# Cross-attention of a decoder layer: scores in four 64x64 array tiles, and transposes and value matmuls of a tile in separate groups

## The diff under test

The scores now contract over 64 rows, the eight heads of one half: `kbd` keeps only the eight heads that share the row half, and each of the four matmuls has its own quarter of the array (row half by heads, column half by sequence). `kbd` has half the columns. The value matmuls of a tile come in one group after the scores, ahead of the projections; the eight transposes come in one group later in the slot. The transpose of `attn`, which stood amid the pairs, comes after that group. The projection of the next group's values and its eviction by VectorE move within the slots in which a group ends and the next begins. The number of matmuls and transposes stays as it was.

```diff
--- before.py
+++ after.py
@@ -598,6 +598,7 @@
             return ctx.enter_context(nc.semaphore("b_" + name))
 
         PAIRS = HX // 2
+        HALF = HX // 2
         DV = DX + 1
         SCALE = float(DX) ** -0.5
 
@@ -606,7 +607,7 @@
 
         qT = sb("qT", [P, 2, GROUP])
         kT = sb("kT", [P, GROUP])
-        kbd = sb("kbd", [P, 2, GB, HX, SEQ])
+        kbd = sb("kbd", [P, 2, GB, HALF, SEQ])
         vbd = sb("vbd", [P, 2, GB, PAIRS, 2, DV])
         masked = sb("masked", [P, GT, SEQ])
         limit = sb("limit", [P, 2, GT, SEQ])
@@ -682,7 +683,6 @@
 
         S_BANK, O_BANK, T0, T1, M_BANK, W_BANK = 0, 2, 4, 5, 6, 7
         XT_COL, AT_COL, WO_COL, LG_COL = 0, P, 0, P
-        HALF = HX // 2
         BODY = 2 * GT
 
         with nc.Block() as block:
@@ -740,7 +740,7 @@
                         sp.wait_ge(s_mm, (g - 1) * GT)
                     for h in range(HX):
                         rows = slice(h * DX, (h + 1) * DX)
-                        sp.dma_start(kbd[rows, e, :, h, :],
+                        sp.dma_start(kbd[rows, e, :, h % HALF, :],
                                      kT[rows, :].rearrange("p (s k) -> p s k", s=GB)
                                      ).then_inc(s_k[e], 16)
 
@@ -865,21 +865,55 @@
                         pe.wait_ge(s_k[k // GT], 16 * HX * (it + 1))
                     if past(t, 1):
                         pe.wait_ge(min_d, t)
+                        pe.sem_inc(carry_d, 1)
                     for half in range(2):
+                        heads = slice(half * HALF * DX, (half + 1) * HALF * DX)
                         for b in range(2):
                             seq = 2 * (k % GT) + b
                             last = mm(banks[SEQ * b:SEQ * b + SEQ, S_BANK + half, :],
-                                      qT[:, k // GT, seq * SEQ:(seq + 1) * SEQ],
-                                      kbd[:, k // GT, seq, half * HALF:(half + 1) * HALF
-                                          ].rearrange("p h k -> p (h k)"),
+                                      qT[heads, k // GT, seq * SEQ:(seq + 1) * SEQ],
+                                      kbd[heads, k // GT, seq].rearrange("p h k -> p (h k)"),
                                       start=True, stop=True)
                     last.then_inc(s_mm, 1)
+
+                def values(t, it, k):
+                    pe.wait_ge(pt_ev, 2 * (t - 2))
+                    pe.wait_ge(v_ev, group(it, k if turns(t, k) else k - 3) + 1)
+                    if past(t, 5):
+                        pe.wait_ge(an_d, t - 4)
+                    if places(t, k, 1):
+                        pe.wait_ge(rt_ev, it - 1)
+                    for j in range(PAIRS):
+                        for b in range(2):
+                            col = j * 2 * DV
+                            last = mm(banks[SEQ * b:SEQ * b + SEQ, O_BANK + (k - 3) % 2,
+                                            col:col + 2 * DV],
+                                      probT[:, (k - 3) % 2, j, SEQ * b:SEQ * b + SEQ],
+                                      vbd[:, (k - 3) // GT % 2, 2 * ((k - 3) % GT) + b, j
+                                          ].rearrange("p h d -> p (h d)"),
+                                      start=True, stop=True)
+                    last.then_inc(av_mm, 1)
+
+                def turn_probabilities(t, it, k):
+                    pe.wait_ge(exp_d, t - 1)
+                    if there(t, 3):
+                        pe.wait_ge(pt_ev, 2 * (t - 2))
+                    if feeds(t, k, 0):
+                        pe.wait_ge(q_ev, group(it, k) + 2)
+                        pe.wait_ge(k_ev, group(it, k) + 2)
+                    for j in range(PAIRS):
+                        last = nc.tensor.transpose(
+                            banks[:, T0 + j // 4, (j % 4) * P:(j % 4 + 1) * P],
+                            prob[:, (k - 2) % 4, 2 * j:2 * j + 2, :].rearrange(
+                                "p h k -> p (h k)"), ident[:])
+                        if j % 4 == 3:
+                            last.then_inc(tp_mm, 1)
 
                 def slot(t, it, k):
                     if there(t, 0):
                         scores(t, it, k)
                     if there(t, 3):
-                        pe.wait_ge(pt_ev, 2 * (t - 2))
+                        values(t, it, k)
                     if feeds(t, k, 0):
                         project_qk(group(it, k) + 1, 1 - k // GT, it + k // GT)
                     if there(t, 5):
@@ -896,44 +930,18 @@
                             pe.wait_ge(at_ev, t - 4)
                         nc.tensor.transpose(banks[:, M_BANK, XT_COL:XT_COL + P],
                                             xn[:, k % 2, :], ident[:]).then_inc(xt_mm, 1)
-                    for j in range(PAIRS):
-                        if there(t, 2):
-                            if j == 0:
-                                pe.wait_ge(exp_d, t - 1)
-                                if feeds(t, k, 0):
-                                    pe.wait_ge(q_ev, group(it, k) + 2)
-                                    pe.wait_ge(k_ev, group(it, k) + 2)
-                            last = nc.tensor.transpose(
-                                banks[:, T0 + j // 4, (j % 4) * P:(j % 4 + 1) * P],
-                                prob[:, (k - 2) % 4, 2 * j:2 * j + 2, :].rearrange(
-                                    "p h k -> p (h k)"), ident[:])
-                            if j % 4 == 3:
-                                last.then_inc(tp_mm, 1)
-                        if there(t, 3):
-                            if j == 0:
-                                pe.wait_ge(v_ev, group(it, k - 3) + 1)
-                                if past(t, 5):
-                                    pe.wait_ge(an_d, t - 4)
-                                if turns(t, k):
-                                    pe.wait_ge(v_ev, group(it, k) + 1)
-                                if places(t, k, 1):
-                                    pe.wait_ge(rt_ev, it - 1)
-                            for b in range(2):
-                                col = j * 2 * DV
-                                last = mm(banks[SEQ * b:SEQ * b + SEQ, O_BANK + (k - 3) % 2,
-                                                col:col + 2 * DV],
-                                          probT[:, (k - 3) % 2, j, SEQ * b:SEQ * b + SEQ],
-                                          vbd[:, (k - 3) // GT % 2, 2 * ((k - 3) % GT) + b, j
-                                              ].rearrange("p h d -> p (h d)"),
-                                          start=True, stop=True)
-                            if j == PAIRS - 1:
-                                last.then_inc(av_mm, 1)
-                        if j == PAIRS // 2 and there(t, 4):
+                    if there(t, 2):
+                        turn_probabilities(t, it, k)
+                    if there(t, 4):
+                        pe.wait_ge(an_d, t - 3)
+                        if there(t, 6):
+                            pe.wait_ge(xt_ev, t - 5)
+                        nc.tensor.transpose(banks[:, M_BANK, AT_COL:AT_COL + P],
+                                            attn[:, k % 2, :], ident[:]).then_inc(at_mm, 1)
+                    if feeds(t, k, 3):
+                        if there(t, 4):
                             pe.wait_ge(an_d, t - 3)
-                            if there(t, 6):
-                                pe.wait_ge(xt_ev, t - 5)
-                            nc.tensor.transpose(banks[:, M_BANK, AT_COL:AT_COL + P],
-                                                attn[:, k % 2, :], ident[:]).then_inc(at_mm, 1)
+                        project_v(1 - k // GT, O_BANK + k % 2)
                     if there(t, 6):
                         pe.wait_ge(xt_ev, t - 5)
                         if there(t, 5):
@@ -949,10 +957,6 @@
                                       weights[:], onehot[:].rearrange("p e t -> p (e t)"),
                                       start=True, stop=True)
                         last.then_inc(rt_mm, 1)
-                    if feeds(t, k, 3):
-                        if there(t, 4):
-                            pe.wait_ge(an_d, t - 3)
-                        project_v(1 - k // GT, O_BANK + k % 2)
 
                 project_qk(0, 0, 0)
                 project_v(0, O_BANK)
@@ -1241,8 +1245,8 @@
                             limit[:, k // GT, k % GT, None, :].to_broadcast([P, HX, SEQ]),
                             ALU.min).then_inc(min_d, 1)
                     route(t, it, k, 1)
-                    if turns(t, k):
-                        values_ev(group(it, k), k // GT, O_BANK + (k - 1) % 2)
+                    if feeds(t, k, 3):
+                        values_ev(group(it, k) + 1, 1 - k // GT, O_BANK + k % 2)
                     if there(t, 5):
                         dve.wait_ge(wo_mm, t - 4)
                         if (k - 5) % GT == 0:
```

## The computation

```python
# one decoder layer: 128 sequences x 64 tokens x 128 features
x = layernorm(x + linear_attention(x))
x = layernorm(x + cross_attention(x, ctx_1024))      # the part that changes
x = layernorm(x + routed_experts(x))                 # 8 experts, the top one of each token

def cross_attention(q, k, v, mask, wq, bq, wk, bk, wv, bv, wo, bo):   # k = v = ctx_1024
    NUM_HEAD, DK = 16, 8
    Q = (q @ wq + bq).reshape(b, s, NUM_HEAD, DK).transpose(0, 2, 1, 3)
    K = (k @ wk + bk).reshape(b, -1, NUM_HEAD, DK).transpose(0, 2, 1, 3)
    V = (v @ wv + bv).reshape(b, -1, NUM_HEAD, DK).transpose(0, 2, 1, 3)
    score = einsum('bhqd,bhkd->bhqk', Q, K) / sqrt(DK)
    attn = softmax(where(mask, -1e9, score), axis=-1)
    x = einsum('bhqk,bhkd->bhqd', attn, V)
    return x.transpose(0, 2, 1, 3).reshape(b, s, NUM_HEAD * DK) @ wo + bo
```

## Baseline

| measure | value |
|---|---|
| time, median of 3 runs | 1155.07 us (1149.05 to 1191.19) |
| the profiled execution, own time | 1151.38 us |
| its span | 1149.6 us |
| TensorE matmul (PE) busy | 1016.6 us, 88% |
| TensorE weight load (PEld) busy | 619.6 us, 54% |
| VectorE (DVE) busy | 704.0 us, 61% |
| ScalarE (ACT) busy | 512.5 us, 45% |
| GpSimd (POOL) busy | 441.1 us, 38% |
| PE busy in 450 to 600 us, in 600 to 750 us | 147.50 us, 146.23 us |
| granted TensorE clock in these two stretches | 0.81, 0.88 of full speed |
| DVE busy in these two stretches | 80.43 us, 86.99 us |

### One profiled run, no edit

How to read it: one execution, slowest core, us unless ns; L and a number is a source line. 1 busy time by engine, 2 the same in 40 slices (tenths; PEclk the granted TensorE clock), 3 DMA queues, 4 the chain that set the end, 5 groups by cost and what they waited for, 6 DMA issues and landing times. The chain is left out here.

```text
span 1149.6 us, 22146 instructions
## 1 busy us (share of the span) xinstructions
PE 1016.6 (88%) x6202; PEld 619.6 (54%) x6203; DVE 704.0 (61%) x1876; ACT 512.5 (45%) x1312; POOL 441.1 (38%) x507
## 2 busy tenths in 40 slices
PE   6999999998659999999999999999999706999993
PEld 3554554554315555555555555555555505888883
DVE  5778778777565544555545555654554333777784
ACT  4656566565313333334434344443433313555552
POOL 0221212212353322233434334342343372777776
PEclk9999999999778876888868889976877556999997
DMA  4300101100010000001000000000122011211110
GB/s 115 47 28 28 36 18 36 36 19 1 19 44 22 19 15 5 19 24 29 19 14 28 25 28 23 21 18 21 38 78 63 16 52 36 56 53 51 54 51 17
DMA packets 65678, 38.01 MB, mean 33 GB/s; under 512 B 33455, under 2 KB 58432, under 8 KB 65616
## 3 DMA queue, kind: packets, MB, share of 16 engines
q1 hardware_dynamic: 61040, 28.26, 9.8%
q0 software_dynamic: 4576, 9.00, 2.3%
HBM read 23.51 MB, written 9.98 MB: 29 GB/s over the span
## 5 line engine op out<-in xcount | busy, mean ns | idle before, releaser
L822 POOL TENSOR_TENSOR b_prob<-b_prob,b_top 128x1024 f32<-128x1024 f32 x64 | 121.5, 1898 | 301.2 <-DVE b_top L1272 301.2
L871 PE MATMUL banks<-b_kbd,b_qT 128*64 128x512 f32 x512 | 177.9, 832 | 13.9 <-DMA b_kbd<-b_kT 12.2
L906 PE MATMUL banks<-ident,b_prob 128*128 128x128 f32 x512 | 172.7, 340 | 7.9 <-ACT b_qT L977 5.1
L923 PE MATMUL banks<-b_vbd,b_probT 128*64 128x18 f32 x2048 | 162.1, 233 | 4.3 <-DVE b_vbd L1067 3.7
L1238 DVE TENSOR_TENSOR b_prob<-banks,b_limit 128x1024 f32<-128x1024 f32 x64 | 78.4, 1225 | 127.4 <-PE banks L871 124.7
L923 PEld LDWEIGHTS banks<-b_vbd,b_probT 128*64 128x64 f32 x2048 | 111.0, 149 | 81.3 <-issue 36.4
L994 ACT ACTIVATE b_probT<-banks 128x512 f32<-128x512 f32 x128 | 76.1, 594 | 114.4 <-PE banks L906 112.7
L1475 ACT ACTIVATE c_hT<-banks,c_be_now 128x128 f32<-128x128 f32 x284 | 81.2, 368 | 79.2 <-PE banks L1434 76.5
L253 POOL TENSOR_TENSOR a_og<-a_o,a_gate 128x512 f32<-128x512 f32 x32 | 39.9, 1268 | 196.4 <-ACT a_o L406 196.4
L1434 PE MATMUL banks<-c_xT,c_w_now 128*128 128x128 f32 x568 | 83.4, 291 | 10.4 <-DVE c_be_now L1534 4.4
L832 POOL DMA_INDIRECT sorted_x<-b_staged,b_slot_i x64 | 63.3, 990 | 73.1 <-ACT b_staged L1027 49.8
(11 more groups left out here) (184 smaller groups left out, 1775.0 us busy)
## 6 DMA issues: line engine op xcount, KB each, us to landing
c_rows<-sorted_x SPq DMA_DIRECT2D x71, 65.0 KB, 1.6
a_xT<-in_xT SPq DMA_DIRECT2D x16, 256.0 KB, 2.8
stream<-in_x SPq DMA_DIRECT2D x16, 256.0 KB, 3.1
b_kbd<-b_kT SPq DMA_DIRECT2D x256, 16.0 KB
streamT<-in_w SPq DMA_DIRECT2D x16, 256.0 KB, 3.1
b_ctx<-in_ctxT SPq DMA_DIRECT2D x14, 256.0 KB, 2.7
out<-c_final,c_token POOLq DMA_INDIRECT x71
sorted_x<-b_staged,b_slot_i POOLq DMA_INDIRECT x64
```

Source lines behind the costliest of these rows:

```text
L822: nc.gpsimd.tensor_tensor(prob[:, k % 4], prob[:, k % 4], top[:, k % 2, :, None].to_broadcast([P, HX, SEQ]), ALU.subtract).then_inc(sub_d, 1)
L871: last = mm(banks[SEQ * b:SEQ * b + SEQ, S_BANK + half, :], qT[:, k // GT, seq * SEQ:(seq + 1) * SEQ], kbd[:, k // GT, seq, half * HALF:(h ...
L906: last = nc.tensor.transpose(banks[:, T0 + j // 4, (j % 4) * P:(j % 4 + 1) * P], prob[:, (k - 2) % 4, 2 * j:2 * j + 2, :].rearrange("p h k ...
L923: last = mm(banks[SEQ * b:SEQ * b + SEQ, O_BANK + (k - 3) % 2, col:col + 2 * DV], probT[:, (k - 3) % 2, j, SEQ * b:SEQ * b + SEQ], vbd[:, ...
```

## A guess before measuring

TensorE was taken to bound cross-attention. Slots falling from about 8.1 to 7.3 us, 0.8 us times 64, plus about 2 us from the smaller `kbd`, gave some 53 us: 1155 to 1102 us, range 1040 to 1170.

## Measured

Faster: a run takes 11.5% less time than it did.

The changed kernel takes 1021.22 us (median of 10 runs, 1012.11 to 1028.35); beside it the kernel before took 1172.38 us (median of 10 runs, 1147.52 to 1191.19). The ratio is 0.885, with a 95% interval of 0.880 to 0.889. It compares fast runs alone, as in some executions, above all of the kernel before, the granted clock is lower and the time some per cent longer, so it is not the quotient of the two medians. The profiled span falls from 1149.6 to 1017.7 us. The forecast was 1102 us, with a range of 1040 to 1170 us.

What follows compares the result with a forecast made beforehand.

Steps and rivals of the forecast that it cites:

- what interleaving cost: In a cross-attention slot at the full clock, transposes and value matmuls taken apart need 3.0 us instead of 3.5, 0.5 less.
- the scores: The four score matmuls of a cross-attention slot fall from 1.94 us to about 1.0 at the full clock, 0.9 less.
- strongest way to the other side: New stalls and fewer streamed columns keep TensorE at 1.2 GHz four fifths of the time, kernel about 1190 us; slower 0.18.
- the direction of the clock: TensorE in cross-attention gets a somewhat lower share of the full clock than before, with slots averaging 7.3 us.
- the stalls: TensorE waits in each slot for ScalarE's second `probT` copy: 0.6 us at the full clock, none at the half.
- the base: Cross-attention slots average about 8.1 us before and 7.3 after; at the half clock, about 13 us falls to 10.
- The 2 us for the smaller `kbd`: Zeroing the smaller `kbd` saves about 2 us, counted once beside the savings of the 64 slots.

## Looking back

### Why the prediction was wrong in size

The direction was right: a large gain in cross-attention. The size was not: 53 us were forecast from 1155 us, and the ratio of 0.885 is about 133 us of 1155. The main cause of the gain is the order of the transposes and value matmuls, not the score tiles. With the scores as before, the transposes and values in two groups and the projection of the next group's values moved, the kernel took 1014.61 us, 0.880 of before; with the groups but without that move it took 1064.55 us, 0.923. With the new score tiles alone it took 1185.6 us, 1.028 of before. In a slot at the full clock the order saves 1.85 us, which in 64 slots would be 118 us (an estimate); the changed kernel is 123.5 us shorter between its first and last slot. A higher clock and new waits are in that number too, and their shares were not separated.

- **Failed: what interleaving cost.** The prediction took eight pairs of a transpose and its value matmuls as 3.5 us at the full clock and 3.0 when apart. They took 3.77 us, and the two groups take 1.92: a gain of 1.85 us where 0.5 was forecast. This is the step that missed. The 3.5 came from 0.43 us for a pair, which is the first pair of the slot it read; six of the eight take 0.48 or 0.49. No measured step stood behind the 0.5. A transpose uses the whole array and a value matmul 64 of its columns. In a kernel whose value matmuls use all 128 columns, eight pairs took 4.0 us and two groups 4.47, so alternating two kinds of work is not itself the cost; alternating two array shapes is. The trace shows it at each step: with one shape a weight load starts 0.11 to 0.14 us ahead of its matmul, while the matmul before it runs, and at a change of shape weight load and matmul start together, 0.20 to 0.26 us after the transpose and 0.23 us after the first value matmul. The Trainium skill, "TensorEngine Tiling (Array Packing)", section "Key Properties", has it that a change of tiling mode drains TensorE. The trace agrees, with transposes 0.11 us apart in a group and 0.20 to 0.26 us from a transpose to the values behind it. Lost overlap of value matmuls in the two column halves is at most 0.2 us of it: the fourth of four value instructions starts 0.09 us after the first in a pair and 0.07 us in the group.
- **Right in size, wrong in worth: the scores.** The prediction had the score matmuls of a slot falling from 1.94 us to 1.0; they take 1.09. But alone the shorter scores made the kernel slower, and beside the groups they added no gain (1021.22 us with them, 1014.61 us without). The granted clock paid it back: between 400 and 700 us it was 0.81 before, 0.64 with the new tiles alone, 0.96 with the groups alone and 0.86 with both. The new tiles issued twice, which only adds work, brought 0.64 back to 0.82 and the time from 1185.6 to 1171.12 us. The prediction named a lower clock as its strongest way to the other side, and gave a slower kernel 0.18; the lower clock came in the kernel with the score tiles alone, and the groups outweighed it in the whole change.
- **Failed: the direction of the clock.** A somewhat lower clock share than before was expected for the change; it rose from 0.81 to 0.86 between 400 and 700 us. The groups raised it and the score tiles lowered it. Why grouping raises it was not isolated.
- **Half right: the stalls.** In each slot at the full clock a wait of 0.6 us was forecast for the second copy of the transposed probabilities (`probT`) by ScalarE. It is there with 0.66 us in one slot read at the full clock, but over the stage it comes to 15.4 us in 27 waits, 0.24 us per slot. Two larger ones were not foreseen: waits of TensorE for VectorE's residual (33.2 us) and for its layernorm output (23.3 us). With these the stage is shared between TensorE, busy 240 of 300 us, and VectorE, busy 234 of them.
- **Not priced: the moved value projection.** The prediction gave it no term. Without the move, beside the groups, the kernel takes 50 us more. At each new group TensorE waited up to 4.2 us for VectorE to evict the projected values, 56.2 us in all, and worked at a lower clock, 0.89 in place of 0.96. Without the groups, the projections of keys and queries and the first transposes stood ahead of the values and filled that time. The move is what lets the groups give their whole gain.
- **Failed: the base.** The average slot was taken as 8.1 us going to 7.3, and no row gave the 8.1. It was 8.76 and became 6.80: 1.96 us less, 63 times, is 123.5 us. A slot at the half clock was taken as about 13 us, some twice the 6.56 of the full clock; one before took 11.07 us (from 785.72 to 796.79 us), so a low clock cost less than was thought. The 2 us for the smaller `kbd` were right: the pipeline starts 2.1 us earlier.

### What to carry to other kernels

When matmuls of different array shapes take turns in a loop, compare the distance from one to the next with the distance within a run of one shape; here eight alternations cost as much again as the work itself. Once the order is changed, look for the wait that the old order had hidden, and move its producer as well. A shorter matmul phase is worth nothing until the granted clock beside it has been read: here a stage with less matmul work ran slower.

### What was not expected of the hardware

**Less work, lower clock.** With the score matmuls shortened and everything else as before, TensorE was busy the same 295 of 300 us, and its mean granted clock went from 0.81 to 0.64 of full speed; with the same matmuls issued twice it was 0.82. Here a busy share near 100% did not hold the upper clock.

**VectorE's layernorm output became nearly five times longer.** The same instruction (128x128 f32, `tensor_scalar`, one per tile) has a median of 346 ns before and 1634 ns after (minimum, median, maximum; first and last start), first before, then after:

```profile
L1220 DVE TENSOR_SCALAR b_xn<-b_resid,b_moments,b_rstd x64: 293/346/1505, 368.3 to 915.0; 128x128 f32<-128x128 f32 x64
```

```profile
L1224 DVE TENSOR_SCALAR b_xn<-b_resid,b_moments,b_rstd x64: 345/1634/1985, 360.1 to 782.8; 128x128 f32<-128x128 f32 x64
```

In the faster pipeline 50 of the 64 start while GpSimd subtracts, against 24 before, and 45 of the 50 end within 0.15 us of the subtraction; those clear of a subtraction take at most 347 ns. The timeline after:

```profile
526.53 1.90 POOL L822 TENSOR_TENSOR b_prob<-b_prob,b_top 128x1024 f32<-128x1024 f32 x1 [1.79 <-DVE b_top L1276]
526.62 1.89 DVE L1224 TENSOR_SCALAR b_xn<-b_resid,b_moments,b_rstd 128x128 f32<-128x128 f32 x1
...
528.56 0.33 PE L931 MATMUL banks<-ident,b_xn 128*128 128x128 f32 x1 [0.81 <-DVE b_xn L1224]
```

The two end at 528.43 and 528.51 us, and TensorE waits 0.81 us behind them. The Trainium skill, "SBUF — State Buffer", section "Who interferes with whom", has VectorE and GpSimd share a pair of ports that one instruction holds to its end, and names `tensor_scalar` among those that can ask for it. The trace agrees in the times above; what the kernel would gain without the overlap was not tried.
